# Query squares summed from two float16 halves made by GpSimd, and layer norms moved inside VectorE's list for a head

### Which function is being tuned?

```python
q = (layernorm(x) @ Wq).reshape(B, Sq, H, D)        # per head 256 x 128
k = (ctx @ Wk).reshape(B, Skv, H, D)                # per head 1601 x 128
v = (ctx @ Wv).reshape(B, Skv, H, D)
q = q * rsqrt(mean(square(q), -1) + EPS) * gq       # the query squares of this case
k = k * rsqrt(mean(square(k), -1) + EPS) * gk
attn = softmax(einsum(q, k) / sqrt(D))
x = x + tanh(g_xattn) * (einsum(attn, v) @ Wo)
x = x + tanh(g_ffn) * ffn(layernorm(x))             # router, routed and shared experts
```

### What was edited?

ScalarE writes each query's squares, scaled by 1/16 (the scale 0.25 stands inside the square), into one buffer. GpSimd copies them to float16 and subtracts to get a low half, at the end of its list for head h and for the query of head h+4. TensorE sums both halves in step U with a float16 column of ones, and VectorE multiplies the sums by 16. VectorE's layer norm work moves from the end of its list to a new step Y between A and T3. The statistics of finished tokens are taken during the later batches, and the last batch's norms fall on heads 6 to 13.

```diff
-    DVE_STEPS = "T0 O D T1 {0} M0 L E T2 {1} F A T3 {2} M1 W {3} {4}"
+    DVE_STEPS = "T0 O D T1 {0} M0 L E T2 {1} F A Y T3 {2} M1 W {3} {4}"
...
-        one_col = sb("one_col", [P, 2], F32)
+        one_col = sb("one_col", [P, 4], F16)
...
-        q_sq = sb("q_sq", [P, 2, SQ], F32, att)
+        q_sq = sb("q_sq", [P, SQ], F32, att)
+        q_sq16 = sb("q_sq16", [P, 2, SQ], F16, att)
...
+            def query_squares(b, h):
+                n = b * H + h
+                pool.wait_ge(q_sq_s, n + 1)
+                pool.wait_ge(rq_ps, n + 2)
+                pool.sem_inc(paced_pool, 1)
+                pool.tensor_copy(q_sq16[:, 0, :], q_sq[:, :]).then_inc(q_sq_hi, 1)
+                pool.wait_ge(q_sq_hi, n + 1)
+                pool.tensor_tensor(q_sq16[:, 1, :], q_sq[:, :], q_sq16[:, 0, :], ALU.subtract).then_inc(q_sq_lo, 1)
...
                 if is_batch(b, -1) and h == H - 3:
                     for i, k in enumerate(SPLIT_AT):
                         ctx_low(0, i, k)
+                if there(b, h, 4):
+                    query_squares(*at(b, h, 4))
+                if is_batch(b, -1) and h == H - 3:
                     split_wq(1)
                 if is_batch(b, 0) and h == 0:
                     key_norms(0, 1)
@@ TensorE
-                pe.wait_ge(f_xn, 2 * g + 2)
+                pe.wait_ge(f_xn, NT - QT if g < NT // 2 - 1 else NT)
...
-                pe.sem_inc(paced_pe, 1)
+                pe.wait_ge(q_sq_lo, n + 1)
                 for t in range(QT):
-                    m = pe.matmul(SUM_PS[:, 2 * t + u:2 * t + u + 1], q_sq[:, u, t * P:(t + 1) * P], one_col[:, 0:1],
-                                  start=True, stop=True)
+                    sums, tokens = SUM_PS[:, 2 * t + u:2 * t + u + 1], slice(t * P, (t + 1) * P)
+                    pe.matmul(sums, q_sq16[:, 0, tokens], one_col[:, 0:1], start=True, stop=False)
+                    m = pe.matmul(sums, q_sq16[:, 1, tokens], one_col[:, 0:1], start=False, stop=True)
                 m.then_inc(rq_ps, 1)
@@ ScalarE
+                act.wait_ge(q_sq_lo, n)
...
-                act.activation(q_sq[:, u, :], Q_BANK[:, 0:SQ], ACT.Square).then_inc(q_sq_s, 1)
+                act.activation(q_sq[:, :], Q_BANK[:, 0:SQ], ACT.Square, scale=Q_SCALE).then_inc(q_sq_s, 1)
@@ VectorE
+            NORM_ORDER = [*range(2, NT - QT), 0, 1]
...
-                dve.tensor_scalar(rs3[:, 0, :], SUM_PS, D * EPS, None, ALU.add).then_inc(rq_mean, 1)
+                dve.tensor_scalar(rs3[:, 0, :], SUM_PS, 1.0 / Q_SCALE ** 2, D * EPS, ALU.mult, ALU.add).then_inc(rq_mean, 1)
...
-            def last_batch(h):
-
-                per = -(-(NT - QT) // 7)
-                if 4 <= h < 11:
-                    ln_stat(range(per * (h - 4), min(per * (h - 3), NT - QT)))
-                elif h == 11:
-                    ln_aggregate(range(NT - QT))
+            def finished_tokens(b, h):
+
+                done = range((b - 1) * QT, b * QT)
+                if h == (14 if b < B - 1 else 3):
+                    ln_stat(done)
+                if h == (15 if b < B - 1 else 4):
+                    ln_aggregate(done)
+                if b == B - 1 and h == 5:
                     dve.wait_ge(ln_aggr, NT - QT)
                     token_rsqrt(0, NT - QT)
-                elif 12 <= h < 16:
-                    for t in range(4 * (h - 12), min(4 * (h - 11), NT - QT)):
+                if b == B - 1 and 6 <= h < 14:
+                    for t in NORM_ORDER[2 * (h - 6):2 * (h - 5)]:
                         token_norm(t)
+
+            def between_scores(b, h):
+                if h == STATS_AT and prepares(b + 1):
+                    tokens_stats(b + 1)
+                if h == NORM_AT and prepares(b + 1):
+                    tokens_norm(b + 1)
+                if 1 <= b < B:
+                    finished_tokens(b, h)
...
+                    elif kind == "Y":
+                        between_scores(b, h)
```

More of the change, by code:

```diff
@@ L122, in flamingo_layer @@
     P_SCALE = 1024.0
+    Q_SCALE = 0.25
     LN_P_SCALE = 6.931471805599453
@@ L331, in flamingo_layer @@
         w_hi_s, gate_s, q_sq_s, ctx_lo_s = map(sem, ("w_hi_done", "gate_tanh", "q_squared", "ctx_lo_done"))
+        q_sq_hi, q_sq_lo = sem("q_squares_hi"), sem("q_squares_lo")
         rq_mean, rk_chain, rq_chain, xt_hi_s, wk_th = map(sem, (
@@ L610, in _ @@
             n = 2
-            pool.memset(one_col[:, 0:1], 1.0).then_inc(c_done, 1)
-            pool.memset(one_col[:, 1:2], 1.0).then_inc(c_done, 1)
+            pool.memset(one_col[:, 0:2], 1.0).then_inc(c_done, 1)
+            pool.memset(one_col[:, 2:4], 1.0).then_inc(c_done, 1)
             for i in range(4):
@@ L766, in _ @@
             key_norms(0, 0)
+            query_squares(0, 0)
             periods(period)
@@ L1530, in period @@
                         ring(use_of(b + 1, kind, h, i))
[L1531 to L1534, removed]
                 if is_batch(b, -1) and h < H - 1:
                     value_out_rest(*((0, 4) if h == H - 3 else (4, 8)))
-                if is_batch(b, B - 1):
-                    last_batch(h)
                 if is_batch(b, B) and h < 2:
```

### What did one profiled run look like?

One profiled execution on the slowest core, in us unless ns is written; L12 is line 12 of the kernel. 1 busy time (PEld: TensorE's weight loads), 2 busy tenths in 40 slices (PEclk: granted clock), 3 DMA queues, 4 the chain that ended last, 5 costly groups with the idle time before them and its releaser, 6 DMA issues.

```text
span 1973.1 us, 41323 instructions
## 1 busy us (share of the span) xinstructions
PE 1865.4 (95%) x13346; PEld 1301.9 (66%) x13346; DVE 1478.9 (75%) x3275; ACT 1356.3 (69%) x1970; POOL 1013.9 (51%) x1544
## 2 busy tenths in 40 slices
PE   6899999999999999999999999999999999788998
PEld 3456676666766676766766676666666777565565
DVE  4677877888778877887888788887888778855334
ACT  4677777777777777777777777777777777543332
POOL 3256664566465754675466646664566544413003
PEclk8999999999999999999999999999999999899999
DMA  5389999999999999999999999989998999967113
GB/s 188 115 197 224 229 193 223 220 235 197 231 198 236 199 234 203 227 225 202 222 225 231 203 222 221 235 192 214 221 231 177 214 240 235 200 134 302 46 57 97
DMA packets 929376, 399.29 MB, mean 202 GB/s; under 512 B 874753, under 2 KB 902545, under 8 KB 928017
## 3 DMA queue, kind: packets, MB, share of 16 engines
q1 hardware_dynamic: 918992, 364.18, 87.5%
q0 software_dynamic: 10176, 32.51, 5.2%
HBM read 153.30 MB, written 25.20 MB: 90 GB/s over the span
## 4 chain that ended last, share of the span: by engine, by line
PE 80%; DVE 7%; issue 4%; POOL 4%; ACT 3%; SPq 1%; DMA 1%; DVEq 0%; POOLq 0%; ACTq 0%
PE bank L352 17%; PE bank L353 16%; PE bank L354 16%; PE score_banks L352 9%; PE score_banks L354 8%; PE score_banks L353 8%; POOL pq_lo L678 3%; DVE sp L1455 3%; PE bank L903 1%; ACT pq_hi L1204 1%; SPq L509 1%; DVE ht_lo L1640 1%; PE bank L845 1%; DMA rk_bcast<-keys_inverse_norms 1%; PE bank L1040 1%
## 5 line engine op out<-in xcount | busy, mean ns | idle before, releaser
L1455 DVE CUSTOM_DVE_ANT_0 sp<-score_banks,rk_bcast 128x802 f32<-128x802 f32 (+1 forms) x512 | 507.0, 990 | 252.0 <-PE score_banks L354 232.4
L678 POOL TENSOR_TENSOR pq_lo<-sp,pq_hi 128x1601 f16<-128x1601 f32 x128 | 414.2, 3236 | 528.1 <-ACT pq_hi L1204 528.1
L352 PE MATMUL bank<-pt_hi,ctx_hi 128*128 128x256 f16 (+1 forms) x1664 | 454.6, 273 | 7.1 <-issue 7.1
L354 PE MATMUL bank<-pt_hi,ctx_lo 128*128 128x256 f16 (+1 forms) x1664 | 454.2, 273 | 0.0
L353 PE MATMUL bank<-pt_lo,ctx_hi 128*128 128x256 f16 (+1 forms) x1664 | 454.1, 273 | 0.0
L1197 ACT ACTIVATE sp<-sp,nbias,rq 128x1601 f32<-128x1601 f32 x256 | 439.6, 1717 | 17.7 <-DVE nbias L1465 16.3
L1147 ACT ACTIVATE k_sq<-bank 128x512 f32<-128x512 f32 (+1 forms) x416 | 248.0, 597 | 271.1 <-PE bank L354 249.1
L1204 ACT ACTIVATE pq_hi<-sp 128x1601 f16<-128x1601 f32 x256 | 393.4, 1537 | 50.6 <-DMA pt_lo<-pq_lo 47.6
L352 PE MATMUL score_banks<-ctxt_hi,qp_hi 128*128 128x401 f16 (+1 forms) x1024 | 343.1, 335 | 29.8 <-DVE mx L1455 29.7
L353 PE MATMUL score_banks<-ctxt_lo,qp_hi 128*128 128x401 f16 (+1 forms) x1024 | 341.9, 334 | 0.0
L354 PE MATMUL score_banks<-ctxt_hi,qp_lo 128*128 128x401 f16 (+1 forms) x1024 | 341.8, 334 | 0.0
(11 more groups left out here) (274 smaller groups left out, 3166.1 us busy)
## 6 DMA issues: line engine op xcount, KB each, us to landing
rk_bcast<-keys_inverse_norms SPq DMA_DIRECT2D x128, 800.5 KB, 5.6
split_weights<-w POOLq DMA_DIRECT2D x54, 256.0 KB, 5.4
w<-split_weights SPq DMA_DIRECT2D x8, 1536.0 KB, 17.4
w_f<-_L_ffn_gate_up_proj_dram POOLq DMA_DIRECT2D x32, 256.0 KB, 5.7
ctx_f<-in_ctx_dram SPq DMA_DIRECT2D x8, 768.0 KB
pt_hi<-pq_hi SPq DMA_TRANSPOSE x256, 5.7
pt_lo<-pq_lo SPq DMA_TRANSPOSE x256, 5.2
w_f<-in_L_ffn_down_proj_dram POOLq DMA_DIRECT2D x16, 256.0 KB, 5.8
```

What stands on the lines that cost most here:

```text
L352: pe.matmul(ps, lhs[0], rhs[0], start=start, stop=False)
L354: return pe.matmul(ps, lhs[1], rhs[0], start=False, stop=stop)
L678: pool.tensor_tensor(pq_lo[0][:, 0:KV], SP[u][0][:, :], pq_hi[0][:, 0:KV], ALU.subtract).then_inc(s_lo0, 1)
L1455: dve.tensor_tensor_reduce(two(SP[u][q]), ps, two(RK[u]), 1.0, NEG, ALU.mult, ALU.max, mx2[:, q, j % 2:j % 2 + 1]).then_inc(s_scd, 1)
```

### How long did it take before?

| what | value |
|---|---|
| median of 3 runs | 1982.42 us (1978.89 to 1982.44) |
| profiled execution, time and span | 1974.82 us, span 1973.1 us |
| busy: TensorE, VectorE, ScalarE, GpSimd | 95%, 75%, 69%, 51% |
| chain that ended last: PE, DVE, POOL, ACT | 80%, 7%, 4%, 3% |
| weight load, 128x128 float32 squares (median) | 192 ns |
| weight load, 128x128 float16 queries (mean) | 97 ns |

### What was expected?

TensorE was taken to bound the kernel, busy 95% of the span. Waits of 49 us less 13 absorbed leave 36; less about 26 gained, that is 10 us slower: 1992 us, range 1963 to 2018.

### Did it help?

Slower: a run takes 2.0% more time than it did.

| kernel | median | range | ratio to before |
|---|---|---|---|
| before, with a fourth run | 1980.93 us | 1978.89 to 1982.44 | |
| changed | 2018.91 us | 2017.74 to 2020.3 | 1.0196 (1.0171 to 1.0221) |

The change makes the kernel 38 us slower. The spans of the profiled executions are 1973.1 and 2016.1 us, 43.0 us apart.

What follows compares the result with a forecast made beforehand.

Steps and rivals of the forecast that it cites:

- The main cause: At the query sums, TensorE waits for GpSimd's halves, last in its list for a head; 36 us after absorption.
- the size of the waits: TensorE's waits for the halves: 1.7 us at one head, 2.9 behind key norms, 7 a batch, 49 in all.
- what is absorbed: TensorE's later waits for VectorE absorb perhaps 13 us of the 49 us lost, so 36 us remain.
- the layer norms: Last batch's norms moved ahead of the fourth score reduction, off heads 12 to 15: a gain of 5 to 10 us.
- The gain: TensorE's query sums: four float16 passes take 0.19 to 0.25 us instead of 0.37, 15 to 23 us over 128 heads.

### Why the prediction had the direction right and the size wrong

The forecast was 10 us slower, 1992 us, range 1963 to 2018; measured were 38 us, 2018.91 us.

**The main cause, foreseen.** TensorE waits at the query sums for float16 halves that GpSimd makes behind other work in its list. The gaps ahead of the sums come to 75 us over the trace, where there were none before. That the wait costs and not the work: with the halves made but not read, and the sums in float32 without a wait, the kernel took 1982.0 us beside 1977.8 for the kernel before, GpSimd being as busy (1189 us). That it is the order in GpSimd's list: with the halves (and the token roots) ahead of the expert weight halves, and everything else in the changed order, the time fell from 2018.9 to 1983.0 us, where the kernel before took 1981.0.

**First miss, the size of the waits.** The prediction read the lateness off the trace before: 1.7 us behind weights, 2.9 us behind the key norms, 7 us a batch, 49 us in all. Measured were 2.2 and 3.5 us at those places and 75 us in all. This is the step that failed: each wait is about 0.5 us longer than read, and over the 40 waits that the view counts that is 20 of the 26 us. Sums that the reading had nearly in time became waits too. Three terms make the 0.5 us up. TensorE reaches the sums up to 0.27 us sooner, because its own sums of the head before got that much shorter; the prediction counted the gain and the lateness as independent, though the gain adds to the lateness. The two halves take 1.15 us from the start of the first to the end of the second (844.67 to 845.91 us has 1.24, 932.12 to 933.27 has 1.15), not 1.0. And 0.15 us pass from the end of the low half to TensorE's start (933.27 to 933.42).

**Second miss, what is absorbed.** The prediction took off 13 us that TensorE's existing waits for VectorE would absorb. Those waits did shrink, from 29.7 to 14.4 us. But with the norms put back to the end of VectorE's list they stood at 26.2 us, so the waits at the sums alone did not absorb 13 us. And the idling brought costs that ate the 15 us up: other waits grew by 7 us, and TensorE ran longer at the lower clock. The mean granted clock fell from 0.988 to 0.982, by my estimate (span times what is missing to 1) 13 us more. Behind each of the seven waits of about 3.5 us the granted clock is low for some 4 us (0.58 from 934 to 938 us), which costs about 1.3 us. Behind the waits of about 2 us it fell in some batches (0.64 behind 2.01 us at 1281.06) and not in others (1.00 behind 2.18 us at 846.06, where the lag to the kernel before goes from 24.5 to 24.3 us at the next head). What decides that stays open. The prediction had no term for the clock. The Trainium skill, page "TensorE: Matmul & The Clock Gate", section "Part 1: The HAM clock gate", states that idling puts the array at 1.2 GHz and activity puts it back at 2.4 GHz; this trace agrees, with score matmuls 0.33 us apart behind the wait and 0.17 us later on.

**Third miss, the layer norms.** They were credited with 5 to 10 us. No run shows that gain for certain. With the norms moved and nothing else changed, the kernel took 1984.35 us against 1977.77, 6 us slower (ratio 1.0031, 1.0006 to 1.0056). Beside the squares the move shows no loss: with it the ratio is 1.0196 (1.0171 to 1.0221), without it 1.0236 (1.0201 to 1.0270). The waits in the last batch's final heads did shrink, as read: from query head 14 of that batch to the end the lag to the kernel before falls by 13.3 us. But the chain of short steps that makes the inverse roots now stands ahead of the fourth score reduction, and there, at 1673.48 us, one step on 14 numbers a partition took 3.13 us beside a GpSimd pass, TensorE idled 4.98 us, and the lag grew by 7.0 us. Timelines of the kernel before, at two of the four heads with norms, and of the changed kernel:

```profile
1705.55 3.03 DVE L1414 TENSOR_SCALAR xn<-x_all,mv,lnr 128x256 f32<-128x256 f32 x4
1719.49 3.15 DVE L1414 TENSOR_SCALAR xn<-x_all,mv,lnr 128x256 f32<-128x256 f32 x4
...
1679.76 0.51 PE L355 MATMUL score_banks<-ctxt_hi,qp_hi 128*128 128x401 f16 x1 [4.98 <-DVE mx L1474]
```

In the kernel before the same step took 0.17 us, and it was one norm at each of those two heads that took 2.1 and 2.2 us instead of 0.4. In all six kernels with the norms moved one step of the chain took 3.1 to 3.2 us; in the two without, the longest took 1.0 us. So, net of that meeting, the last batch gained 6 us in this trace and 4 us in that of the norms alone, near the low end of the credit. What the prediction left out is the seven batches before it: in the trace with the norms alone their heads lose 16.5 us to the kernel before (from 4.8 us ahead to 11.7 us behind), most of it at query heads 12 to 14. The mechanism of that loss stays open.

**The gain, undersized.** The slot of the four passes was estimated from the ratio of the weight loads at 0.19 to 0.25 us, a gain of 15 to 23 us. It is 0.10 us: the four float16 passes start 25 ns apart, where the float32 ones took 92 ns each on average. The gain is 0.27 us a head, 34.6 us in all. The durations of weight loads (96 and 192 ns) were the wrong measure: four loads of 96 ns went by in 0.10 us here, so they overlapped, and only starts count. The Trainium skill, page "TensorE: Matmul & The Clock Gate", section "Weight-path perf modes — Fast Weight Load (FWL) and DoubleRow", states a faster weight read for 128 weights that are not float32; the 25 ns here fit it, though no run here takes the mode away.

The errors partly cancel. The waits are 26 us more than forecast. For absorption the forecast took off 13 us, where the trace shows 15 off, 7 on and 13 on, net 5 on: 18 us more. The norms' credit of about 7 us does not show as a term of its own. The shorter sums give 16 us more than the middle of the estimate (34.6 against 19). That is 26 + 18 + 7 - 16 = 35 us above the forecast's 10, where the two traces are 33 us above it (43.0) and the medians 28 us (38).

**The cure that failed.** Putting the halves ahead of all that follows, at every head, took away the gaps at the sums (75 to 3 us) and still made the kernel slower, 2032.9 us: the token roots and the key norms have readers of their own, and VectorE's wait for the roots alone came to 32.1 us. Moving TensorE's sums 1.7 us later gave 1986.4 us: the wait went from 65.6 to 10.5 us, but VectorE, which reads the sums next, then waited 43.0 us for them. No arrangement that was tried beat the kernel before beyond its interval; whether one with all deadlines met does was not tried.

### What carries over to other kernels?

When work moves from the engine that bounds the kernel to an engine that is half idle, don't read the busy share: read, head by head, when the helper is free and when the reader wants the result, and put the reader's own speed-up and the hand-over time on the lateness. A queue in fixed order has a deadline for each entry, so an entry may be put ahead only of work that nobody reads soon; here that was the expert weights, and not the roots. A wait of a few microseconds on TensorE can cost more than its length, since a slow clock may follow it.

### What did the runs show of the hardware?

A short GpSimd copy takes far longer when it meets VectorE's subtraction over 1601 columns, whose two inputs lie in SBUF. In the changed kernel 16 of the 128 copies took over 1 us instead of 0.4, and each of the 16 ended 0.25 us behind such a pass of VectorE. Timelines of VectorE and GpSimd:

```profile
1183.43 1.83 DVE L1495 TENSOR_TENSOR pq_lo<-sp,pq_hi 128x1601 f16<-128x1601 f32 x1 [0.52 <-ACT pq_hi L1222]
1183.86 1.66 POOL L722 CAST q_sq<-q_sq 128x256 f16<-128x256 f32 x1 [3.43 <-ACT q_sq L1201]
```

The other way round, VectorE's step on 14 numbers is held for the length of GpSimd's low half:

```profile
1673.37 3.22 POOL L681 TENSOR_TENSOR pq_lo<-sp,pq_hi 128x1601 f16<-128x1601 f32 x1 [0.16 <-ACT pq_hi L1222]
1673.48 3.13 DVE L362 TENSOR_SCALAR lnr<-lnr 128x14 int32<-128x14 int32 x1
```

Both end together (1676.59 and 1676.61 us). The Trainium skill's page "SBUF — State Buffer", section "Who interferes with whom", says that the two engines share a port pair, an exclusive lock for which whoever issues first blocks the other, and names VectorE operations with two SBUF inputs and `tensor_scalar` (in its two-port modes) among those that can contend for it. The trace agrees in both directions. So the place of a small step in VectorE's list can cost 3 us.
